# DLRM tower: layer 1 of tile 2 placed ahead of tile 3's dots, and three and four gathers released behind the dots of tiles 1 and 2

**Trace summary.** How to read it: one execution, slowest core, us unless ns; L and a number is a source line. 1 busy time by engine, 2 the same in 40 slices (tenths; PEclk the granted TensorE clock), 3 DMA queues, 4 the chain that set the end, 5 groups by cost and what they waited for, 6 DMA issues and landing times. The chain is left out here.

```text
span 121.0 us, 2635 instructions
## 1 busy us (share of the span) xinstructions
PE 106.7 (88%) x1036; PEld 92.5 (76%) x1036; DVE 85.2 (70%) x170; ACT 78.1 (65%) x146; POOL 56.3 (47%) x64
## 2 busy tenths in 40 slices
PE   0059999999999999999999997599599979999991
PEld 0045788787888888888888996698589978999990
DVE  5779949999999999988651799687126680476002
ACT  4177548999989899793953599569325490448020
POOL 3577777877777777777760000068103800000000
PEclk9999999999999999999999999999999999999999
DMA  2899999885667889852110000001100100000000
GB/s 105 289 406 383 389 389 390 298 293 194 169 244 274 282 312 256 337 233 69 45 43 22 0 5 0 5 22 46 27 0 5 43 22 5 0 0 8 0 0 1
DMA packets 5582, 16.97 MB, mean 140 GB/s; under 512 B 1473, under 2 KB 1729, under 8 KB 5442
## 3 DMA queue, kind: packets, MB, share of 16 engines
q1 hardware_dynamic: 3890, 13.64, 30.3%
q0 software_dynamic: 1536, 3.15, 9.0%
q10 hardware_dynamic: 144, 0.02, 0.1%
HBM read 16.80 MB, written 0.00 MB: 139 GB/s over the span
## 5 line engine op out<-in xcount | busy, mean ns | idle before, releaser
L337 POOL DMA_INDIRECT rows<-tbl,ids_sb x48 | 53.1, 1107 | 16.6 <-issue 12.1
L509 DVE TENSOR_SCALAR onehot<-ids_row,row_number 128x1024 fp32r<-128x1024 int32 x49 | 33.4, 750 | 2.6 <-PE acc_ps L620 1.8
L355 DVE COPY z<-dots_ps 30x128 f32<-30x128 f32 (+5 forms) x80 | 21.0, 263 | 5.9 <-PE dots_ps L682 3.8
L610 PE MATMUL acc_ps<-onehot,table_hi 128*128 128x512 f32 x68 | 18.4, 425 | 7.5 <-ACT table_hi L378 7.5
L378 ACT ACTIVATE z<-dots_ps 30x128 f32<-30x128 f32 (+5 forms) x80 | 19.7, 246 | 8.3 <-PE dots_ps L682 7.2
L610 PEld LDWEIGHTS acc_ps<-onehot,table_hi 128*128 128x128 f32 x68 | 13.7, 206 | 11.3 <-issue 7.3
L378 ACT ACTIVATE table_hi<-table_raw 128x1024 fp32r<-128x1024 f32 (+1 forms) x16 | 15.1, 978 | 8.1 <-DMA table_raw<-picked_tables 8.1
L682 PE MATMUL dots_ps<-cols 128*64 128x52 f32 x512 | 16.4, 222 | 4.1 <-DVE z L355 2.0
L682 PEld LDWEIGHTS dots_ps<-cols 128*64 128x64 f32 x512 | 15.6, 138 | 5.3 <-issue 2.5
L522 DVE TENSOR_TENSOR table_lo<-table_raw,table_hi 128x1024 fp32r<-128x1024 f32 (+1 forms) x16 | 17.1, 1114 | 0.8 <-ACT table_hi L378 0.8
L620 PE MATMUL acc_ps<-onehot,table_lo 128*128 128x512 f32 x68 | 17.3, 407 | 0.0
(11 more groups left out here) (43 smaller groups left out, 76.2 us busy)
## 6 DMA issues: line engine op xcount, KB each, us to landing
table_raw<-picked_tables SPq DMA_DIRECT2D x14, 512.0 KB, 7.1
ids_row<-ids_picked SPq DMA_DIRECT2D x7, 512.0 KB, 4.4
table_raw<-w SPq DMA_DIRECT2D x1, 1536.0 KB, 7.2
rows<-tbl,ids_sb POOLq DMA_INDIRECT x48, 4.4
w_sb<-w SPq DMA_DIRECT2D x1, 512.0 KB, 10.7
table_raw<-picked_tables SPq DMA_DIRECT2D x2, 128.0 KB, 4.5
dense_sb<-dense SPq DMA_DIRECT2D x1, 256.0 KB, 10.3
ids_sb<-ids ACTq DMA_DIRECT2D x1, 24.0 KB, 3.1
```

What stands on the lines that cost most here:

```text
L337: nc.gpsimd.indirect_dma_start(rows[:, t % GATHER_RING, n, :], None, tables[GATHERED[n]][:, :], index).then_inc(rows_in[t][g], 16)
L355: last = copy(z[QUAD * q:QUAD * q + rows_of, t % 2, :, QUAD * s + b0:QUAD * s + b1], src.rearrange("i b c -> i c b"))
L509: nc.vector.tensor_scalar(onehot[:, c], ids_row[:, pair % IDS_RING], row_number[first_row][:, c:c + 1], None, ALU.is_equal).then_inc(oneho ...
L610: last = nc.tensor.matmul(sums[i], table_hi[:, p % 2, i, c, :], onehot[:, c, i, :], start=first and c == ORDER[p][0], stop=False)
```

**Old kernel.**

| | before |
|---|---|
| time, median of 3 runs | 122.51 us (122.15 to 122.63) |
| profiled execution: its own time | 122.81 us |
| profiled execution: span in the trace | 121.0 us |
| granted TensorE clock | 1.000 |
| TensorE matmul busy | 106.7 us (88%) |
| TensorE weight load busy | 92.5 us (76%) |
| VectorE busy | 85.2 us (70%) |
| ScalarE busy | 78.1 us (65%) |
| GpSimd busy | 56.3 us (47%) |

**Computes.**

```python
e = jnp.stack([tbl_f[ids[:, f]] for f in range(26)], axis=1)           # 512 x 26 x 128
x = jnp.concatenate([dense[:, None, :], e], axis=1)                    # 512 x 27 x 128
dots = jnp.einsum('bnd,bmd->bnm', x, x)[:, triu_i, triu_j]             # 512 x 351
h = jnp.concatenate([dense, dots, dense], axis=1)                      # 512 x 607
h = jnp.maximum(h @ W_top1 + b_top1, 0.0)                              # 512 x 512
h = jnp.maximum(h @ W_top2 + b_top2, 0.0)                              # 512 x 256
y = h @ W_top3                                                         # 512 x 1
```

**Modification.** It changes four things. The number of gathers that GpSimd issues behind the dots of tile 1 falls from four (k = 41 to 44) to three, and behind the dots of tile 2 it rises from three to four. Layer 1 of tile 2 is put ahead of the dots of tile 3, with the last two turns of tile 3 between its blocks; layer 2 of tile 2 stays behind these dots. Layers 2 and 3 of tile 1 write to two banks of `dots_ps` in place of `acc_ps`, so that layer 2 of tile 1 waits until the columns of tile 2 are moved. ScalarE and VectorE get the order of calls that goes with it.

```diff
--- before.py
+++ after.py
@@ -78,8 +78,8 @@
 BREATH = 256
 
 
-PAUSES = {41: 1, 45: 2}
-LANDED = {0: 41, 2: 45}
+PAUSES = {41: 1, 44: 2}
+LANDED = {0: 41, 2: 44}
 
 LO_AFTER = [[0], [1], [2, 3]] + [[p + 1] for p in range(3, NP - 1)] + [[]]
 
@@ -208,10 +208,10 @@
         dots_ps = psum("dots_ps", [P, QUAD, 2, SLOTS])
         acc_ps = [psum("acc_ps0", [P, 512]), psum("acc_ps1", [P, 512])]
         turn_ps = [psum("turn_ps0", [P, 4, P]), psum("turn_ps1", [P, 4, P])]
-        spare = [dots_ps[:, 8 * i:8 * (i + 1)].rearrange("p b e c -> p (b e c)") for i in range(2)]
+        spare = [dots_ps[:, 8 * i:8 * (i + 1)].rearrange("p b e c -> p (b e c)") for i in range(4)]
 
         def picked_ps(pair):
-            return [acc_ps[0][:], acc_ps[1][:]] if (PAIRS - 1 - pair) % 2 == 0 else spare
+            return [acc_ps[0][:], acc_ps[1][:]] if (PAIRS - 1 - pair) % 2 == 0 else spare[0:2]
 
         def h1_ps(o):
             return acc_ps[0][:, o * P:(o + 1) * P] if o < H1_ACT else acc_ps[1][:, 0:P]
@@ -219,10 +219,14 @@
         def h2_ps(t, o):
             if t >= TILES - 2:
                 return turn_ps[o][:, 0, :]
+            if t == TILES - 3:
+                return spare[2 + o][:, 0:P]
             return acc_ps[0][:, 3 * P:4 * P] if o == 0 else acc_ps[1][:, P:2 * P]
 
         def y_ps(t):
-            return turn_ps[1][0:1, 1, :] if t >= TILES - 2 else acc_ps[1][0:1, 2 * P:3 * P]
+            if t >= TILES - 2:
+                return turn_ps[1][0:1, 1, :]
+            return spare[3][0:1, P:2 * P] if t == TILES - 3 else acc_ps[1][0:1, 2 * P:3 * P]
 
         ids_in = sem("ids_in")
         breathed = sem("breathed")
@@ -478,17 +482,22 @@
                 evacuate(0, i, 2)
             move_group(2, 0)
             move_group(2, 2)
-            for t in range(TILES):
-                if t + 1 < TILES:
-                    evacuate(t + 1, 0, 0)
-                activate1(t)
-                if t + 1 < TILES:
-                    evacuate(t + 1, 0, 2)
-                activate2(t)
-                if t == 0:
-                    move_group(3, 0)
-                if t == 1:
-                    move_group(3, 2)
+            evacuate(1, 0, 0)
+            activate1(0)
+            evacuate(1, 0, 2)
+            activate2(0)
+            move_group(3, 0)
+            evacuate(2, 0, 0)
+            activate1(1)
+            evacuate(2, 0, 2)
+            activate2(1)
+            move_group(3, 2)
+            activate1(2)
+            evacuate(3, 0, 0)
+            activate2(2)
+            evacuate(3, 0, 2)
+            activate1(3)
+            activate2(3)
 
         @block.vector
         def _(dve):
@@ -574,22 +583,32 @@
                     under(0, i, s)
                     over(0, i, s)
             move_group(2, 1)
-            for t in range(TILES):
-                if t >= 1:
-                    move_y(t - 1)
-                if t == 1:
-                    move_group(3, 1)
-                if t + 1 < TILES:
-                    under(t + 1, 0, 1)
-                    over(t + 1, 0, 1)
-                    under(t + 1, 0, 3)
-                activate1(t)
-                if t + 1 < TILES:
-                    over(t + 1, 0, 3)
-                activate2(t)
-                if t == 1:
-                    move_group(3, 3)
-            move_y(TILES - 1)
+
+            def first_three(t):
+                under(t, 0, 1)
+                over(t, 0, 1)
+                under(t, 0, 3)
+
+            first_three(1)
+            activate1(0)
+            over(1, 0, 3)
+            activate2(0)
+            move_y(0)
+            move_group(3, 1)
+            first_three(2)
+            activate1(1)
+            over(2, 0, 3)
+            activate2(1)
+            move_y(1)
+            move_group(3, 3)
+            activate1(2)
+            first_three(3)
+            activate2(2)
+            over(3, 0, 3)
+            move_y(2)
+            activate1(3)
+            activate2(3)
+            move_y(3)
 
         @block.tensor
         def _(pe):
@@ -665,6 +684,10 @@
                     pe.wait_ge(cleared, 2)
                 if t in LANDED:
                     landed(LANDED[t])
+                if t == TILES - 1:
+                    for engine in ("scalar", "vector"):
+                        pe.wait_ge(h2_ready[engine], TILES - 2)
+                    pe.wait_ge(y_moved, TILES - 2)
                 if t == 1:
                     pe.wait_ge(rest_moved, 2)
                 for engine in ("scalar", "vector"):
@@ -693,26 +716,30 @@
                 for o in range(K1):
                     if t >= 1 and o == 0:
                         pe.wait_ge(h1_ready["scalar"], t)
-                        pe.wait_ge(h2_ready["scalar"], min(t, TILES - 2))
+                        pe.wait_ge(h2_ready["scalar"], 1)
                     if t >= 1 and o == H1_ACT:
                         pe.wait_ge(h1_ready["vector"], t)
-                        pe.wait_ge(y_moved, min(t, TILES - 2))
+                        pe.wait_ge(y_moved, 1)
                     nc.tensor.matmul(h1_ps(o), w1_sb[:, CHUNKS, o * P:(o + 1) * P],
                                      dense_t[:, t * P:(t + 1) * P], start=o in (0, H1_ACT), stop=False,
                                      skip_group_check=True)
 
-            def layer1(t, blocks):
+            def layer1(t, blocks, ends=True):
                 pe.wait_ge(z_ready["scalar"], 2 * pieces_before(t + 1))
                 pe.wait_ge(z_ready["vector"], 2 * pieces_before(t + 1))
                 for o in blocks:
                     for c in range(CHUNKS):
                         last = nc.tensor.matmul(h1_ps(o), w1_sb[:, c, o * P:(o + 1) * P], z[:, t % 2, c, :],
                                                 start=False, stop=(c == CHUNKS - 1), skip_group_check=True)
-                last.then_inc(layer1_done, 1)
+                if ends:
+                    last.then_inc(layer1_done, 1)
 
             def layer2(t):
                 if t == 0:
                     pe.wait_ge(w2_in, 16)
+                if t == TILES - 3:
+                    for engine in ("scalar", "vector"):
+                        pe.wait_ge(z_ready[engine], 2 * pieces_before(t + 2))
                 if t >= 1:
                     pe.wait_ge(y_moved, t)
                 pe.wait_ge(h1_ready["scalar"], t + 1)
@@ -746,25 +773,35 @@
             turn(2, 1)
             dots(1)
             turn(2, 2)
-            for t in range(TILES):
-                if t >= 1:
-                    layer1_dense(t)
-                if t + 1 == TILES:
-                    layer3(t - 1)
-                layer1(t, range(H1_ACT))
-                layer1(t, (H1_ACT,))
-                layer2(t)
-                if t == 0:
-                    def between():
-                        layer3(0)
-                        turn(3, 0)
-                        turn(3, 1)
-                    dots(2, between)
-                if t == 1:
-                    turn(3, 2)
-                    turn(3, 3)
-                    dots(3, lambda: layer3(1))
-            layer3(TILES - 1)
+            layer1(0, range(H1_ACT))
+            layer1(0, (H1_ACT,))
+            layer2(0)
+
+            def between():
+                layer3(0)
+                turn(3, 0)
+                turn(3, 1)
+
+            dots(2, between)
+            layer1_dense(1)
+            layer1(1, range(H1_ACT))
+            layer1(1, (H1_ACT,))
+            layer2(1)
+            layer1_dense(2)
+            layer3(1)
+            layer1(2, range(2), ends=False)
+            turn(3, 2)
+            layer1(2, range(2, H1_ACT))
+            turn(3, 3)
+            layer1(2, (H1_ACT,))
+            dots(3)
+            layer2(2)
+            layer1_dense(3)
+            layer3(2)
+            layer1(3, range(H1_ACT))
+            layer1(3, (H1_ACT,))
+            layer2(3)
+            layer3(3)
 
 
 def kernel(**inputs):
```

**After the run.** The kernel now needs 3.1% more time.

The changed kernel is slower: 126.67 us (median of 10 runs, 125.49 to 127.74) beside 122.57 us before (median of 10 runs, 121.91 to 123.18). Over the executions no more than 1.5% above the fastest of their kernel the ratio is 1.031, 95% interval 1.026 to 1.035. The times fall into two groups, and they have to be kept apart to understand the number: of 12 recorded executions, 8 show a mean granted TensorE clock of 0.986 and take 126.64 to 127.74 us, and 4 show 0.999 or 1.000 and take 125.25 to 125.87 us.

What follows compares the result with a forecast made beforehand. From 84 us on TensorE was taken to set the end. Two new waits less two old ones, +2.05 + 2.05 - 1.1 - 0.75 = +2.25 us, turned 122.51 into about 124.7 us, range 123.7 to 125.4.

Steps and rivals of the forecast that it cites:

- The wait ahead of layer 2 of tile 1: TensorE, before layer 2 of tile 1: waits until ScalarE has moved tile 2's columns out of the dots' banks, 2.05 us idle.
- The wait ahead of layer 1 of tile 3: TensorE, before layer 1 of tile 3: moving tile 3's columns takes about 5.35 us, 3.3 us covered, 2.05 us idle.
- The two old waits won, ahead of tile 2's and of tile 3's dots: TensorE: the wait for the gather before tile 2's dots shrinks by 1.1 us; layer 1 of tile 2 fills the other, 0.75 us.
- The order of the other matmuls costs nothing: TensorE: the new order of the matmuls outside the counted waits was claimed to add no time.

**Why the prediction was wrong.**

The direction was right (slower), the size was not: 124.7 us was forecast with a range up to 125.4, and 126.67 was measured. The main cause of the measured 4.1 us is two new stretches in which TensorE, the engine that sets the end, stands still: 1.97 us ahead of layer 2 of tile 1, which now waits until ScalarE has moved tile 2's columns out of the banks of the dots, and 1.98 us (1.33 and 0.65) around layer 3 of tile 2, while VectorE moves tile 3's columns. Against them stand 0.90 and 0.75 us of old waits won. On top of it come some 0.4 us of small pieces and, in 8 of 12 executions, about 1.6 us in which TensorE runs at half clock.

- **The wait ahead of layer 2 of tile 1 (forecast 2.05 us): right.** The trace shows 1.97. The kernel before with this wait alone added took 124.70 us beside 122.71, 2.0 us more. With layers 2 and 3 of tile 1 in banks that need no such wait the changed kernel took 123.12 us, within 0.6% of before.
- **The wait ahead of layer 1 of tile 3 (forecast 2.05 us): right.** The trace shows 1.33 + 0.65 us. VectorE's copies, the ReLU and the hand-overs took from 111.27 to 116.80, 5.53 us, where 5.35 were forecast; the matmuls that cover this time took 3.55 us, where 3.3 were forecast. That the two small misses nearly cancel is luck. This wait was not taken out by an experiment; its price is read from the trace.
- **The two old waits won, ahead of tile 2's and of tile 3's dots (forecast 1.1 and 0.75 us): the first came out at 0.90, the second at 0.75.** By the trace the last gather no longer sets the start of tile 2's dots; ScalarE's move of tile 1's columns does, which leaves 0.37 us. The forecast did not say that the fourth gather behind tile 2's dots has its own price: with the new numbers of gathers alone, the last turn waited 1.31 us for rows and the time was no better (122.78 and 123.19 us at full clock, beside 122.71). In the changed kernel layer 1 of tile 2 stands ahead of that turn, and no such wait is left.
- **"The order of the other matmuls costs nothing": nearly.** About 0.4 us is left over in the stretch where the order is new; its parts were not measured one by one. The terms as measured, 1.97 + 1.98 - 0.90 - 0.75 + 0.4, make +2.7 us, so about 125.3 us. That is the low end of the four executions at full clock (125.25 to 125.87), and three of these four lie above 125.4, the end of the range: even without the fall of the clock the sum was somewhat short. With matmuls of no use in both stretches, so at full clock, the kernel took 125.03 us (median of 6), 2.6 us above before (122.40), where 2.25 were forecast.
- **The step that failed: all durations were taken at full clock.** The rows they came from had a granted clock of 1.00 (2.4 GHz), and the sum let TensorE stand still for 2 us twice and go on at that clock; it had no term for a lower clock. In the profiled execution the clock went to 0.50 (1.2 GHz) about 0.8 us after the first stretch and stayed there from 98.8 to about 102.2 us; 16 matmuls took 3.06 us that take 2.05 at full clock behind the same idle time. The stretch from there to tile 3's dots took 9.41 us, and 7.79 in an execution in which it ran at full clock: 1.62 us. Between the medians of the two groups of times it is 1.7 us in the changed kernel, and 2.15 us with layers 2 and 3 of tile 1 in the other banks.

How far the idle stretches bring the fall can be said only in part. With banks, order and gathers kept and both stretches filled with matmuls of no use, none of 6 executions showed the fall, against 8 of 12; if it were equally likely in both kernels, that would come about once in 90 times. With only the second stretch left it came in 1 of 4 (the first filled) and 3 of 10 (the first gone, with layers 2 and 3 of tile 1 in the other banks), with only the first in 1 of 6; in 24 executions of the kernel before, whose longest idle after 84 us is 1.28 us, never. Where the fall came is seen in two traces, one behind the first stretch and one behind the second; for the executions without a trace of their own it is inferred. One rival is left: every fall on record is in a kernel with the new numbers of gathers, also in one in which nothing else was changed (2 of 4). Without them, none came in those 24 executions, nor in 4 of the kernel before with the 2.0 us wait added. A transfer at the moment of the fall isn't needed: the last gather moves its rows as the clock falls behind the first stretch (131 GB/s from 98.5 to 99.0 us), and nothing moves as it falls behind the second (0 GB/s from 115.0 to 116.0). But that an idle stretch brings the fall without the new gathers is not shown.

How often the fall comes, and why in one execution and not in the next, stays open too. The kernel before has an idle stretch of 1.78 us too, just ahead of 76.85 us, and never fell behind it. One stretch of 2.0 us put into the kernel before brought none in 4, and with the new numbers of gathers alone, where 2 of 4 show it, the idle is 1.31 and 0.72 us close to each other (where the clock fell, no trace shows). The Trainium skill, "TensorE: Matmul & The Clock Gate", Part 1: The HAM clock gate, says that the clock is set by a monitor of how busy the engine has lately been, and that this monitor runs freely and does not start with the kernel, so the same kernel meets it at another phase in each execution. The runs here agree with it as far as they go: the same kernel with the same idle stretch is found with and without the fall (8 and 4 of 12). No run here controls the phase.

**What to carry to other kernels.**

When an order of work is changed on the engine that sets the end, follow each buffer to its next reader: putting an output into banks that another engine still has to empty, and pulling forward the work that covered a drain, each cost here what the rows of before said, 2.0 us. An idle stretch of about 2 us on a TensorE that is otherwise busy can have a second price, which the rows of before don't show: the clock behind it may fall to half, for 1.6 us here, and only in a part of the executions, so the forecast needs two cases and the range must hold both. A wait for a late transfer that is removed at one place can come back at the next user of the transfers that were put off: with the new numbers of gathers alone, 1.28 us of waiting became 0.37 us there and 1.31 us at the last turn.

**What the runs showed of the hardware that was not expected.**

In one trace the clock fell after TensorE had stood still for 1.97 us, and not at once: about 0.8 us after the matmuls had started again, for some 3.4 us. In another it fell behind two shorter stretches of 1.34 and 0.65 us with 4 small matmuls between them, again for some 3.4 us (115.2 to 118.7 us). And it did not fall behind 1.97 us of standing still in four executions of the kernel before with that wait added. A program on one core can thus have times in two groups, here 125.25 to 125.87 and 126.64 to 127.74 us, told apart by the mean granted clock of the execution (0.999 to 1.000, and 0.986).
